# A transformer block on one core: the stage behind the first attention moved into the attention's units

### Which function is being tuned?

```python
x = L0_attn_input
xn = _layernorm(x)
s = attn_rope_full(xn) @ Wo.T + bo               # causal, 16 heads, rope over 256 columns
y = xn + mha(rmsnorm(xn, g1), w_qkv, w_o)        # causal, 16 heads, rope over the head's 16
y = y + moe(rmsnorm(y, g2), w_router, w1, w2)    # softmax, top 2, capacity 320, relu experts
out = x + s * silu(y)
```

### What does the change do?

block_mid and HeadsOut go. In the attention, each unit's result is moved by eight DMAs: the heads' rows into a compact tile for a pair of units, the four denominator rows to DRAM. For each pair the denominators are read back as 128 x 64, DVE takes their reciprocals, these go to DRAM and are spread over 16 partitions a head by eight broadcast loads, POOL multiplies, and the quotient is stored. In the 32 units from the seventh on, TensorE multiplies two tiles of 128 tokens by w_o, widened by eight columns w_o diag(g2) w_router, through the scores' ring of three banks; ACT copies the product and squares the sum, POOL adds xn, and for the logits the part of xn, which the projection now computes. The factor of the second RMS norm is applied in the routing. The projection transposes xn and its rotated form only, and applies the first RMS factor to q, k and v after the product. Its loops over batches are unrolled. The final stage reads the quotients, with three buffers, and works on 512 tokens at once in DVE and POOL. In the diff below, sp, pe, act, dve and pool are the engines' programs.

```diff
-                        for t in range(CT):
-                            last = nc.scalar.mul(xr[half][:, t, :], xn[half][:, t, :], rrms[:, t:t + 1])
-                        last.then_inc(xr_ready, 1)
...
+                    nc.vector.scalar_tensor_tensor(ra_v, qk, scale, cos, ALU.mult, ALU.mult)
...
-                        for a, (src, w) in enumerate(((2, w2), (0, w1))):
-                            for k in range(KC):
-                                last = nc.tensor.matmul(ps[:, 5, a * E:(a + 1) * E], xt[half][:, src, k, tok],
-                                                        w[:, k, 2 * E:3 * E], start=(k == 0), stop=(k == KC - 1))
+                        for k in range(KC):
+                            last = nc.tensor.matmul(ps[:, 5, :], xt[half][:, 0, k, tok], wv[:, k, :],
+                                                    start=(k == 0), stop=(k == KC - 1))
                         last.then_inc(v_done, 1)
+                        if q == 0:
+                            pe.wait_ge(wo_turned, 1)
+                            at_least(pe, logits_read, c)
+                        for k in range(KC):
+                            last = nc.tensor.matmul(ps[:, 2, q * EXPERTS:(q + 1) * EXPERTS], xt[half][:, 0, k, tok],
+                                                    wr[:, k, :], start=(k == 0), stop=(k == KC - 1))
+                        if q == CT - 1:
+                            last.then_inc(logits_done, 1)
...
+INVERT_STEP = 6
+NORM_STEPS_AT = {5: (0, 1), 6: (2, 3)}
+PAIRS = UNITS // 2
+DEN_COLS = 2 * GH * T // P
+MID_SLOTS = UB
+MID_UNIT = 7
+MID_TILES = {1: 0, 4: 1}
...
-                def store(u):
+                def move(u):
+                    p = u // 2
                     sp.wait_ge(y_ready, 2 * (u + 1))
-                    sp.dma_start(y_d[u, :, :], yo[u % 2][:, :, :].rearrange("p b c -> p (b c)")
-                                 ).then_inc(y_out[u % 2], 16)
+                    at_least(sp, pair_out[p % 2], 16 * (p // 2))
+                    for h in range(GH):
+                        at = slice(64 * (u % 2) + HD * h, 64 * (u % 2) + HD * (h + 1))
+                        sp.dma_start(pair_y[p % 2][at, :], yo[u % 2][VW * h:VW * h + HD, :, :]
+                                     .rearrange("p b c -> p (b c)")).then_inc(y_moved[u % 2], 16)
+                        den = yo[u % 2][VW * h + HD:VW * h + HD + 1, :, :].rearrange("p b c -> p (b c)")
+                        sp.dma_start(den_d[p, 0, GH * (u % 2) + h:GH * (u % 2) + h + 1, :], den
+                                     ).then_inc(den_out[u % 2], 16)
+                def gather_dens(p):
+                    for n in range(2):
+                        sp.wait_ge(den_out[n], 16 * GH * (p + 1))
+                    at_least(sp, inverted, p - 1)
+                    sp.dma_start(dens[p % 2][:, :], den_d[p, 0, :, :].rearrange("g (q c) -> (g q) c", c=DEN_COLS)
+                                 ).then_inc(den_in, 16)
+                def store_inverse(p):
+                    sp.wait_ge(inverted, p + 1)
+                    sp.dma_start(den_d[p, 1, :, :].rearrange("g (q c) -> (g q) c", c=DEN_COLS), inverse[p % 2][:, :]
+                                 ).then_inc(inverse_out, 16)
+                def spread_inverse(p):
+                    sp.wait_ge(inverse_out, 16 * (p + 1))
+                    at_least(sp, normed, 4 * (p - 1))
+                    for g in range(2 * GH):
+                        sp.dma_start(pair_den[p % 2][HD * g:HD * (g + 1), :],
+                                     den_d[p, 1, g:g + 1, :].broadcast_to((HD, T))).then_inc(spread_in, 16)
+                def store(p):
+                    sp.wait_ge(normed, 4 * (p + 1))
+                    sp.dma_start(yn_d[p, :, :], pair_y[p % 2][:, :]).then_inc(pair_out[p % 2], 16)
+                def mid_rows(slot):
+                    return bass.ds(2 * P * slot, 2 * P)
+                def load_mid(slot):
+                    b, at = slot // GROUPS, slice(2 * P * (slot % GROUPS), 2 * P * (slot % GROUPS + 1))
+                    for k in range(KC):
+                        p = KC * b + k
+                        sp.wait_ge(pair_out[p % 2], 16 * (p // 2 + 1))
+                    if slot >= 2:
+                        sp.wait_ge(st_read, mid_uses(slot - 2, 1) + 1)
+                        sp.wait_ge(z_ready, 2 * (slot - 1))
+                    sp.dma_start(yt[slot % 2][:, :, :], yn_d[KC * b:KC * (b + 1), :, at].rearrange("k p t -> p k t")
+                                 ).then_inc(yt_in[slot % 2], 16)
...
-                for u in range(UNITS):
+                sp.wait_ge(const_ready, 3)
+                sp.dma_start(z_d[TOK:TOK + SLOTB * P, :].rearrange("(s p) e -> p s e", p=P), zeros[:, :, :]
+                             ).then_inc(dump_out, 16)
+                for u in range(UNITS + 1):
+                    if u >= 4 and u % 2 == 0:
+                        store(u // 2 - 2)
                     if u:
-                        sp.wait_ge(pv_done, STEPS * u)
+                        move(u - 1)
+                        if u >= 3 and u % 2:
+                            spread_inverse(u // 2 - 1)
                         if u + RING - 1 < UNITS:
+                            sp.wait_ge(pv_done, STEPS * u)
                             load(u + RING - 1)
-                        store(u - 1)
+                    if u >= 2 and u % 2 == 0:
+                        gather_dens(u // 2 - 1)
+                    if mid_slot(u + 1) is not None:
+                        load_mid(mid_slot(u + 1))
                     if u + 1 < UNITS:
                         rows(u + 1)
-                store(UNITS - 1)
+                    if mid_slot(u) is not None:
+                        store_mid(mid_slot(u))
+                    if u >= 2 and u % 2 == 0:
+                        store_inverse(u // 2 - 1)
+                spread_inverse(PAIRS - 1)
+                store(PAIRS - 1)
...
+                def mid(slot, tile):
+                    uses = mid_uses(slot, tile)
+                    pe.wait_ge(st_read, uses - BANKS + 1)
+                    if tile == 0:
+                        pe.wait_ge(yt_in[slot % 2], 32 * (slot // 2 + 1))
+                    for k in range(KC):
+                        last = nc.tensor.matmul(st[:, uses % BANKS, 0:OW], yt[slot % 2][:, k, tile * P:(tile + 1) * P],
+                                                wo_routed[:, k, :], start=(k == 0), stop=(k == KC - 1))
+                    last.then_inc(st_ready, 1)
...
+                    nc.scalar.copy(z[slot % 2][:, tile, :], st[:, uses % BANKS, 0:OW]).then_inc(st_read, 1)
...
+                    nc.scalar.activation(junk[t % 2][:, :], z[slot % 2][:, tile, 0:E], ACT.Square,
+                                         accum_out=ssq[:, t:t + 1]).then_inc(ssq_ready, 1)
...
+                def invert(p):
+                    dve.wait_ge(den_in, 16 * (p + 1))
+                    at_least(dve, inverse_out, 16 * (p - 1))
+                    nc.vector.reciprocal(inverse[p % 2][:, :], dens[p % 2][:, :]).then_inc(inverted, 1)
...
+                    if s == INVERT_STEP and u >= 2 and u % 2 == 0:
+                        invert(u // 2 - 1)
...
+                def norm(p, s):
+                    pool.wait_ge(spread_in, 16 * 2 * GH * (p + 1))
+                    for n in range(2):
+                        pool.wait_ge(y_moved[n], 16 * GH * (p + 1))
+                    for q in NORM_STEPS_AT[s]:
+                        at = slice(T // 4 * q, T // 4 * (q + 1))
+                        nc.gpsimd.tensor_tensor(out=pair_y[p % 2][:, at], in0=pair_y[p % 2][:, at],
+                                                in1=pair_den[p % 2][:, at], op=ALU.mult).then_inc(normed, 1)
+                def mid(slot, tile):
+                    t = 2 * slot + tile
+                    pool.wait_ge(st_read, mid_uses(slot, tile) + 1)
+                    nc.gpsimd.tensor_tensor(out=logits[:, :, t], in0=z[slot % 2][:, tile, E:],
+                                            in1=x_logits[:, t, :], op=ALU.add).then_inc(logits_ready, 1)
+                    nc.gpsimd.tensor_tensor(out=z[slot % 2][:, tile, 0:E], in0=z[slot % 2][:, tile, 0:E],
+                                            in1=xn[slot % 2][:, tile, :], op=ALU.add).then_inc(z_ready, 1)
...
-class HeadsOut:
-def block_mid(nc, w_o, w_router, g2, identity, xn_d, y_d, z_d, h_d, logits):
...
+                chain(v.tensor_tensor(full(logits), full(logits), over_experts(rrms[:, :]), ALU.mult))
...
+    BUFS = 3
...
+                            last = nc.tensor.matmul(ps[:, CT * (c % 2) + t, 0:E], yn[c % BUFS][:, k, t * P:(t + 1) * P],
+                                                    wo[:, k, :], start=(k == 0), stop=(k == KC - 1))
+                        last.then_inc(projected, 1)
...
+                    nc.vector.tensor_tensor(s_sb[c % 2][:, :, :], ps[:, CT * (c % 2):CT * (c % 2 + 1), 0:E],
```

(142 more changed lines are left out.)

506 lines of the change are left out of this document (154 added, 352 removed).

### What did one profiled run look like?

How to read it: one execution, slowest core, us unless ns; L and a number is a source line. 1 busy time by engine, 2 the same in 40 slices (tenths; PEclk the granted TensorE clock), 3 DMA queues, 4 the chain that set the end, 5 groups by cost and what they waited for, 6 DMA issues and landing times. The chain is left out here.

```text
span 3003.4 us, 50279 instructions
## 1 busy us (share of the span) xinstructions
PE 2638.1 (88%) x17882; PEld 1378.3 (46%) x17882; DVE 2194.2 (73%) x3458; ACT 1674.5 (56%) x3171; POOL 737.0 (25%) x912
## 2 busy tenths in 40 slices
PE   6999994899999999999999999999998892247867
PEld 3666661344444444444444444444443781135656
DVE  6989874677777777777777777777773676694156
ACT  3555550577777777777777777777777220000222
POOL 4555542122112112112112211211211110002523
PEclk9999995899999999999999999999999895556989
DMA  5888889465665565566566566566550881002587
GB/s 167 231 234 236 240 219 154 67 97 92 97 106 86 93 107 88 92 105 91 94 101 94 93 98 104 87 95 107 87 92 30 274 274 29 0 0 65 119 300 265
DMA packets 372129, 376.32 MB, mean 125 GB/s; under 512 B 44672, under 2 KB 292736, under 8 KB 371936
## 3 DMA queue, kind: packets, MB, share of 16 engines
q1 hardware_dynamic: 365552, 359.62, 58.4%
q0 software_dynamic: 6384, 14.11, 2.1%
HBM read 217.77 MB, written 154.27 MB: 124 GB/s over the span
## 5 line engine op out<-in xcount | busy, mean ns | idle before, releaser
L762 DVE TENSOR_REDUCE b_block_max<-b_sm 128x8 f32<-128x1024 f32 x1152 | 1356.8, 1219 | 394.2 <-PE b_sm L644 393.5
L735 ACT ACTIVATE b_probs<-b_st 128x512 f32<-128x512 f32 x2304 | 1262.3, 600 | 479.9 <-PE b_st L667 466.3
L667 PE MATMUL b_st<-b_qs,b_ks 99*128 99x512 bf16 (+3 forms) x3072 | 786.0, 327 | 15.6 <-DMA b_qs<-b_mrows 12.4
L626 PE MATMUL b_sm<-b_ks,b_qs 96*128 96x512 bf16 (+3 forms) x3072 | 710.6, 331 | 46.0 <-DMA b_ks<-qk_scratch 26.4
L684 PE MATMUL b_acc<-b_probs,b_vv 128*32 128x512 f32 (+3 forms) x6144 | 614.7, 495 | 1.4 <-POOL b_probs L793 1.1
L793 POOL TENSOR_SCALAR_AFFINE_SELECT b_probs<-b_probs 128x1024 f32<-128x1024 f32 (+1 forms) x320 | 293.0, 916 | 1233.5 <-ACT b_probs L735 1233.5
L667 PEld LDWEIGHTS b_st<-b_qs,b_ks 99*128 99x128 bf16 x3072 | 267.8, 97 | 514.8 <-ACT b_probs L735 330.1
L626 PEld LDWEIGHTS b_sm<-b_ks,b_qs 96*128 96x128 bf16 x3072 | 293.7, 98 | 318.5 <-DVE b_block_max L762 61.8
L644 PE MATMUL b_sm<-b_mask,b_neg_ident 128*128 128x256 bf16 (+1 forms) x1280 | 326.4, 255 | 0.0
L684 PEld LDWEIGHTS b_acc<-b_probs,b_vv 128*32 128x32 f32 x6144 | 135.3, 108 | 186.3 <-issue 157.0
L644 PEld LDWEIGHTS b_sm<-b_mask,b_neg_ident 128*128 128x128 bf16 x1280 | 125.3, 98 | 64.7 <-issue 3.1
(11 more groups left out here) (184 smaller groups left out, 2743.1 us busy)
## 6 DMA issues: line engine op xcount, KB each, us to landing
b_qs<-qk_scratch SPq DMA_DIRECT2D x384, 128.0 KB, 6.7
b_ks<-qk_scratch SPq DMA_DIRECT2D x384, 128.0 KB, 7.2
v_scratch<-a_vst SPq DMA_DIRECT2D x128, 256.0 KB, 3.5
b_vv<-v_scratch SPq DMA_DIRECT2D x64, 512.0 KB, 10.8
y_scratch<-b_yo SPq DMA_DIRECT2D x64, 512.0 KB, 12.0
qk_scratch<-a_main_parts SPq DMA_DIRECT2D x128, 192.0 KB, 3.1
qk_scratch<-a_turned_parts SPq DMA_DIRECT2D x128, 192.0 KB, 3.2
c_out_yt<-y_scratch SPq DMA_DIRECT2D x16, 1024.0 KB, 6.8
```

What stands on the lines that cost most here:

```text
L626: return nc.tensor.matmul(out[:, col:col + n], qs[r][0:SROWS, h, t * P:(t + 1) * P], ks[r][0:SROWS, h, first:first + n], start=start, stop ...
L667: last = nc.tensor.matmul(st[:, uses % BANKS, col:col + w], ks[r][0:MASK_TERM, h, j * P:(j + 1) * P], qs[r][0:MASK_TERM, h, 512 * (half + ...
L735: nc.scalar.activation(probs[n % PBUFS][:, h, :], st[:, uses % BANKS, :], ACT.Exp).then_inc(st_read, 1)
L762: nc.vector.tensor_reduce(to, of, AX.X, ALU.max).then_inc(sm_read, 1)
```

### What were the times without the change?

| | |
|---|---|
| time, median of 3 runs | 3004.17 us (2998.12 to 3005.7) |
| the profiled execution: time, span | 3005.16 us, 3003.4 us |
| TensorE (PE) busy | 2638.1 us, 88% |
| VectorE (DVE) busy | 2194.2 us, 73% |
| ScalarE (ACT) busy | 1674.5 us, 56% |
| GpSimd (POOL) busy | 737.0 us, 25% |
| DMA | 376.32 MB, mean 125 GB/s |

### What was expected?

The prediction took TensorE to bound the attention, busy 990 of 1000 us at full clock. Its terms, -176 + 57 + 10 + 15 + 22 - 30 + 8 + 4 = -90 us, gave 2914 us, between 2865 and 2965.

### Did it help?

Run time went up by 10.6%.

The kernel became slower: 3319.35 us median of 4 runs (3311.27 to 3330.27) against 3001.84 us before, a ratio of 1.1056 with a 95% interval of 1.1029 to 1.1084. The forecast was 2914 us.

The account below looks back on a forecast made before the run.

Parts of the forecast that it names:

- 57 us for the matmuls: Attention: the product with the output weights, eight columns wider, adds about 57 us of TensorE work inside 32 units.
- 10 for banks and copies: Attention: extra bank uses in the ring of three, ACT's copies and squares and POOL's adds cost some 10 us.
- the stage behind the attention goes: Behind the first attention: the separate stage, 176 us at clock 0.91, is removed; its output-weight product stays, inside the attention.
- 22 us more for the end of the attention: Attention's end: the exposed chain move, gather, invert, spread, multiply, store, with the next stage's start, costs some 22 us.
- 4 for the routing: Routing: it was forecast to gain 4 us of time, counted as +4 in the sum.
- forecast 30: Final stage, 173 us in the stretch shown: loses the transposes and a fifth of its traffic, 30 us less.
- forecast 8: Projection: loses a third of its first transposes, gains narrow products and weight loads, 8 us more.
- it just fits: SyncE in the attention: 8.8 us left before the row copies hold 8 moves and, every other unit, 8 spreads, 3.7 us each.
- the 15 us for the late denominators: Attention: the denominators' gather queues behind the loads and DVE waits for it in program order, 15 us in all.
- the strongest way to the other side: Attention: late denominators and row copies stall TensorE 2 us in each of 64 units, giving 3042 us; slower had chance 0.08.

### Why was the prediction wrong?

Forecast were 2914 us with 0.9 for faster; the kernel took 3319.35 us against 3001.84 before, 10.6% slower.

Right in mechanism:

- That TensorE sets the pace of the attention and that the product moved into it costs what it takes there. Forecast were 57 us for the matmuls and 10 for banks and copies. With the loads issued behind the row copies, a pair of units with the product takes 58.6 us and one without 55.8, and the attention is 44 us longer than before: about a third less than forecast.
- That the stage behind the attention goes. Forecast were 176 us less, 22 us more for the end of the attention and 4 for the routing, 150 us less in all; measured, the stretch from the attention's last matmul to the routing's first maximum fell from 175.2 to 32.8 us, by 142 us.
- The final stage fell by 42 us (forecast 30). The attention's first matmul came 6 us later (forecast 8).

Wrong is one step: "it just fits", the statement that SyncE's added issues fit into its free time ahead of the row copies, and with it the 15 us for the late denominators. It was worked out by SyncE's issue times alone: 8.8 us to spare before the row copies, 7.4 us of added issues. The spare time was not spare. Behind the last load's issue the DMA engines still work on the loads (the last of them, the values, lands 10.8 us after its issue), and it was this time that let the row copies land in 2.3 us. The added issues in front of the loads moved these towards the row copies: in the pair of units looked at, it was 7.8 us from the first load to the row copies in the odd unit and 10.3 us in the even one, which has no spreads, where it had been 15.4. The row copies then landed together with the last load, after a median of 8.4 us, and the gather of the denominators, issued right behind the loads, after 11.0.

So the strongest way to the other side, named in the prediction as stalls of 2 us in each of 64 units, 128 us in all, with 8 chances in 100 for a slower kernel, is what happened. Against the kernel with the loads issued behind the row copies it cost 451 us in the attention, 7 us a unit:

- TensorE stood still for the row copies for 181 us and for DVE, which waited for the gather in program order, for 148 us, where it had 12 and 19 us before: 298 us more, or 4.7 us a unit and not 2.
- Behind these waits TensorE ran at half clock, for 6.4 us on average, which the forecast left out. Its busy time for the same matmuls rose by 144 us. With 20 matmuls that nothing reads in front of TensorE's wait for the row copies in each second unit, the stretches at half clock fell from 59 to 35 and the time by 47 us.
- The two late transfers hide each other, so neither wait can be priced alone. Only the gather's wait taken away (the reciprocal two steps later) gave 125 us, and TensorE's waits for the row copies rose from 181 to 238 us.

The main cause of the slower time is thus the place of the 13 loads (q, k and v for three units ahead) in SyncE's program, ahead of small transfers that the same unit waits for. With these loads issued behind the row copies, every transfer and all work unchanged, the kernel took 2870.49 us and not 3319.35: 449 us less, and a ratio to the kernel before of 0.9557 (0.9541 to 0.9573). The two traces split it: in the attention TensorE was idle for 306 us less, and its same 13888 matmuls took 144 us less because the clock no longer fell. The sum of the forecast's terms other than the late transfers, -176 + 57 + 10 + 22 - 30 + 8 + 4 = -105 us, is 28 us short of the 133 us less that this version gained in its run beside the kernel before. The added work was 23 us cheaper than forecast and the final stage saved 13 us more; the stage that went gave 8 us less.

That the cause is the order and not the added traffic shows in this run, which moves the same bytes; the share of time in which the DMA engines are busy is even higher in it (0.77 against 0.63 over the same stretch). That a queue of their own doesn't bring the row copies ahead of the loads shows in the run in which ACT issued the row copies: they landed 8.3 us after their issue all the same, and the kernel took 3264.81 us, in one run.

### What carries over to other kernels?

A gap in the issuing engine's program is not free time if the DMA engines are still working off what was issued before it: measure from the last byte's landing, not from the last issue. Issue small transfers that somebody waits for soon ahead of bulk loads that are needed units later; here one such reordering was worth 449 us, and without it a change that gains 4.4% read as a loss of 10.6%. When a wait has been taken away, look which one was hidden behind it before its gain is booked. When TensorE does the same matmuls in two traces, compare its busy time as well as its waits: here a third of the loss stood in no wait.

### What did the hardware show that was not expected?

- In the pair of units looked at closely, TensorE's two idle stretches (5.8 and 5.4 us) each ended at a granted clock of 0.50: it fell from 1.00 some 1 us before the end of the wait and stayed low for 6.8 us. In the unit shown with 20 unread matmuls of 0.22 us in front of the wait it stayed at 1.00. Half clock cost the attention 144 us in all, beside 306 us of idle time.
- 8 KB copies on a queue that carried nothing else (q10) landed after 8.3 us, as late as the 8.4 us in the loads' own queue, and after 1.9 us in the loads' own queue when the loads were issued behind them.
